# Two stages of layer 1 without GpSimd's drain, their semaphores shared, and their loads moved from SyncE to ScalarE

## The chip, the cores and the metric

One core of one Trainium2 chip runs the whole program. The metric is the device time of one execution in microseconds, the median of the runs shown. Lower is better.

## The reference, cut to what matters

The program is a two-layer network over 12,500 nodes (rows) of 256 channels and 200,000 edges. The changed part is the linear attention of layer 1, `_L1_mix_ref`, beside which the source rows of the graph part `_L1_gnn_ref` are collected. The kernel computes in float32.

```
q = (x @ Wq + bq)...; k = (x @ Wk + bk)...; v = (x @ Wv + bv)...
q_phi, k_phi = _phi(q), _phi(k)          # _phi(x) = where(x > 0, x + 1, exp(x))
kv = einsum('blhd,blhe->bhde', k_phi, v)  # summed over all rows
k_sum = k_phi.sum(axis=1)
z = 1.0 / (einsum('blhd,bhd->blh', q_phi, k_sum) + 1e-06)
out = einsum('blhd,bhde,blh->blhe', q_phi, kv, z) @ Wo + bo
x = _layernorm(x + out, ln1_g, ln1_b)
ff = relu(x @ W1 + b1) @ W2 + b2
x = _layernorm(x + ff, ln2_g, ln2_b)
```

Because `kv` is a sum over all rows, the work has two passes over the rows: `context1` forms `kv` and `k_sum`, and `mix1` does all the rest.

## The kernel before

Every stage is a `phase`: it allocates its semaphores and buffers, opens a `Block` in which each engine has its own program, ends with the block's barrier of all engines, clears its semaphores and meets at one more barrier (line 123). The two stages here, `context1` and `mix1`, lie inside an outer phase "rows1" that has its own clearing and barrier.

The rows are taken in 50 groups of 256 (`GROUPS`, each of two tiles of 128). Beside this work GpSimd gathers, with one indirect DMA for 128 edges, the source row of each edge: 1,563 gathers, packed in 196 *lots* of 8 (the last has 3). A ring of four lots in SBUF takes them (`RowLots`, `LOT_SLOTS`). SyncE stores each lot when it has landed, in two DMAs: the whole lot to DRAM (line 2115) and five columns of every row to another place in SBUF (line 2117). GpSimd may reuse a slot when both stores of the lot four before have landed (`stored`). So GpSimd waits for SyncE's stores, and SyncE for GpSimd's gathers.

`context1`, group `gi`: SyncE loads the turned rows `xt` (line 2226) into one of two buffers when the group two before has been used, and then stores its share of 41 lots, each time waiting for the lot. TensorE forms keys and values (line 2257) and adds the group before to `ps_ctx` (line 2246). VectorE adds biases and forms `low` and `fk`; ScalarE takes the exponential; VectorE adds the two (`finish`). Between groups VectorE does `segments`: groups 5 to 8 need the edges' target nodes (`dst`), groups 9 to 12 are four long scans over `mixed`, the attention terms of all edges (3.1 MB). ScalarE issues the loads of `dst` and `mixed` at the stage's start (lines 2273 to 2277). GpSimd gathers lots 0 to 41.

`mix1`: SyncE issues 14 loads of weights (all through line 165), and TensorE and VectorE wait for all of them. Then, for group `gi`, SyncE loads `xt` (2433) and `xr` (2434), stores the result of group `gi - 2` when VectorE has `added` it (2426), waits until that has landed, loads `xx` (2438), and stores its share of the other lots: 154 lots over 50 groups, so three for most groups and four for some, and the last lot behind the last group. VectorE's program for a group is long and in a fixed order: `attention_part`, `norm_part`, `mlp_part` of the group before, `x1_part` (lines 2658 and 2660), `xx_part` (2654). TensorE waits for VectorE's `fq` (line 2476) and `at` (2486). GpSimd gathers lots 42 to 195.

## Time and profile before

| | us |
|---|---|
| median of 3 runs | 7475.46 |
| lowest and highest of them | 7473.19, 7583.15 |
| the profiled execution | 7478.22 |
| its span in the profile | 7476.4 |

The profiled execution is 2.8 us above the median, and its span is 1.8 us shorter than its own time. The program takes 108,422 instructions; the two stages of this change lie between 3078 and 5161 us of the span. Over the whole span TensorE is busy 81%, VectorE 51% and GpSimd 47%, but these shares are means over all stages, with different limits, so that the stages have to be read by themselves.

### The profile page before, as it was taken

What the parts mean: (1) busy time and instruction counts of PE and PEld (TensorE: products, weight loads), DVE (VectorE), ACT (ScalarE), POOL (GpSimd) and SP (SyncE); (2) the same over time, 40 slices, a digit from 0 to 9 for tenths busy, and PEclk for the clock granted to TensorE, in tenths of its full rate; (3) what the DMA queues carried; (4) which work ended last, traced back from release to release, by engine and by line L of the source; (5) the groups of instructions that cost most, each with busy time, mean ns of one, the idle gap of its engine ahead of it and who ended that gap; (6) DMA issues with size and microseconds to landing.
All of it is one profiled execution on the core that took longest, in us unless ns stands there. A gap on an engine that the chain in (4) does not pass through costs nothing. (4 is left out here: it accounts for less than half of the span.)

```text
span 7476.4 us, 108422 instructions
## 1 busy us (share of the span) xinstructions
PE 6039.4 (81%) x27723; PEld 4448.9 (60%) x27724; DVE 3811.6 (51%) x10174; ACT 2065.9 (28%) x4653; POOL 3537.0 (47%) x3672
## 2 busy tenths in 40 slices
PE   6697888888887999666788878785788888896399
PEld 5444556666565777433566666564566666675287
DVE  6111115676676444253455555556566666677700
ACT  3023441000012444211122222221123445665121
POOL 1777776777772111477777777773200000001411
PEclk8898888999998999788889998897899999998699
DMA  7877775666561211577777787784688888665610
GB/s 252 293 265 228 235 239 197 199 198 199 191 198 48 49 66 55 170 221 232 231 244 250 247 249 244 240 245 141 221 253 252 252 250 238 198 201 181 205 33 18
DMA packets 783095, 1482.74 MB, mean 198 GB/s; under 512 B 315406, under 2 KB 545363, under 8 KB 713344
## 3 DMA queue, kind: packets, MB, share of 16 engines
q1 hardware_dynamic: 531264, 945.83, 38.8%
q0 software_dynamic: 168160, 451.64, 20.8%
q10 hardware_dynamic: 83332, 81.34, 3.5%
q8 instruction: 142, 2.33, 0.1%
q14 instruction: 197, 1.61, 0.1%
HBM read 970.28 MB, written 508.94 MB: 198 GB/s over the span
## 5 line engine op out<-in xcount | busy, mean ns | idle before, releaser
L752 POOL DMA_INDIRECT rows_ring<-h_rows,src_idx x1660 | 1569.5, 946 | 639.4 <-issue 485.9
L2108 POOL DMA_INDIRECT x_sb<-xn_rows,src_tile x1563 | 1558.0, 997 | 507.6 <-issue 474.0
L2932 PE MATMUL sums_ps_sum<-x_sb,sums_weighted 128*125 x4124 | 973.5, 389 | 147.0 <-DVE sums_weighted L2896 105.9
L2932 PEld LDWEIGHTS sums_ps_sum<-x_sb,sums_weighted 128*125 128x125 f32 x4124 | 744.7, 187 | 375.7 <-issue 268.3
L2896 DVE SCALAR_TENSOR_TENSOR sums_weighted<-x_sb 128x125 f32 x2062 | 720.7, 350 | 392.8 <-PE sums_ps_sum L2932 285.3
L895 PE MATMUL agg_ps_sum<-rows_ring,agg_sel_w 128*128 128x257 f32 x1820 | 545.8, 444 | 149.3 <-DMA rows_ring<-h_rows,src_idx 140.9
L2862 POOL DMA_INDIRECT node_tops<-tops,last_edge x98 | 94.6, 966 | 984.8 <-DMA x_sb<-row_lots 973.8
L863 DVE TENSOR_SCALAR agg_sel_w<-agg_ps_spots,dst_item,w_item 128x128 f32<-128x128 f32 x1660 | 543.2, 403 | 0.0
L895 PEld LDWEIGHTS agg_ps_sum<-rows_ring,agg_sel_w 128*128 128x128 f32 x1820 | 292.0, 202 | 279.9 <-issue 188.7
L895 PE MATMUL agg_ps_sum<-agg_rows,agg_sel_w 128*128 128x257 f32 x1500 | 419.3, 422 | 10.7 <-issue 10.3
L861 DVE TENSOR_TENSOR agg_sel<-agg_ps_spots,dst_item 128x1280 bf16<-128x1280 f32 x166 | 247.6, 1492 | 327.6 <-PE agg_ps_sum L896 327.6
L2507 PE MATMUL mix_ps_h<-mix_x1t,mix_w 128*128 128x256 f32 x1600 | 392.4, 402 | 0.7 <-ACT mix_x1t L2569 0.7
L2966 ACT ACTIVATE sums_z<-sums_ps_sum 125x257 f32<-125x257 f32 x500 | 193.0, 386 | 716.1 <-PE sums_ps_sum L2932 645.5
L2516 PE MATMUL mix_ps_f<-mix_w,mix_ht 128*128 128x256 f32 x1600 | 372.1, 386 | 0.9 <-ACT mix_ht L2554 0.9
L2507 PEld LDWEIGHTS mix_ps_h<-mix_x1t,mix_w 128*128 128x128 f32 x1600 | 332.9, 208 | 56.8 <-ACT mix_x1t L2569 0.9
L1608 POOL DMA_INDIRECT dst_terms<-terms,first_edge x98 | 95.8, 978 | 527.2 <-ACT mlp_xn L1823 511.9
L2516 PEld LDWEIGHTS mix_ps_f<-mix_w,mix_ht 128*128 128x128 f32 x1600 | 295.7, 190 | 70.4 <-issue 32.8
L3288 POOL TENSOR_TENSOR x_sb<-x_sb,last_xn 128x512 f32 (+1 forms) x50 | 69.0, 1402 | 541.3 <-ACT last_xn L3270 541.3
L932 ACT ACTIVATE x_sb<-agg_ps_sum x99 | 38.0, 384 | 1011.9 <-PE agg_ps_sum L896 1011.9
L895 PEld LDWEIGHTS agg_ps_sum<-agg_rows,agg_sel_w 128*128 128x128 f32 x1500 | 226.4, 191 | 104.5 <-issue 18.8
L896 PE MATMUL agg_ps_sum<-ones_bf,agg_sel 128*128 128x1 bf16 x1660 | 280.0, 169 | 0.0
L2257 PE MATMUL ctx_ps_kv<-ctx_wkv,ctx_xt 128*128 128x512 f32 x400 | 228.9, 726 | 23.0 <-DMA ctx_xt<-xn_turned 23.0
(705 smaller groups left out, 10559.1 us busy)
## 6 DMA issues: line engine op xcount, KB each, us to landing
row_lots<-x_sb SPq DMA_DIRECT2D x195, 1048.0 KB
x_sb<-row_lots SPq DMA_DIRECT2D x195, 1048.0 KB
edge_rows<-rows_ring SPq DMA_DIRECT2D x75, 1290.0 KB
agg_rows<-edge_rows SPq DMA_DIRECT2D x75, 1290.0 KB
fin_z<-sums SPq DMA_DIRECT2D x97, 642.5 KB, 3.8
sums<-sums_z ACTq DMA_DIRECT2D x500, 112.4 KB, 5.5
rows_ring<-h_rows,src_idx POOLq DMA_INDIRECT x1660, 2.8
ctx_xt<-xn_turned SPq DMA_DIRECT2D x100, 256.0 KB
```

Source lines behind the costliest of these rows:

```text
L752: return pool.indirect_dma_start(self.ring[:, item // LOT_ROWS % LOT_RING, item % LOT_ROWS, :], None, self.table, bass.IndirectOffsetOnAxi ...
L861: dve.tensor_tensor(sel[:, u, :, :], places, dst, ALU.is_equal)
L863: op = dve.tensor_scalar(sel_w[:, u, j, :], spots[:, :], g.dst_item[:, at + j:at + j + 1], g.w_item[:, at + j:at + j + 1], ALU.is_equal, A ...
L895: pe.matmul(ps[:, bass.ds(off, W)], sel_w[:, u, j, :], tiles[:, j, 0:W], start=False, stop=False, skip_group_check=True)
L896: pe.matmul(ps[:, bass.ds(off + W, 1)], sel[:, u, j, :], g.ones_bf[:, 0:1], start=False, stop=False, skip_group_check=True).then_inc(item_ ...
L2108: pool.indirect_dma_start(self.ring[:, s, i, :], None, g.xn_rows, bass.IndirectOffsetOnAxis(g.src_tile[:, tile:tile + 1], 0)).then_inc(sel ...
L2257: mm = pe.matmul(ps[u][j][:, :], chunk(xt, u, c, j), wkv[:, c, :], start=(c == 0), stop=(c == KC - 1))
L2507: mm = pe.matmul(ps_h[i][:, m % 2, :], w1[:, c, m * P:(m + 1) * P], x1t[:, c, :], start=(c == 0), stop=(c == KC - 1))
L2516: pe.matmul(ps_f[:, j, :], ht[:, m, j * P:(j + 1) * P], w2[:, m, :], start=(m == 0), stop=False)
L2896: dve.scalar_tensor_tensor(weighted[:, s + j, :, :], nodes[:, bass.ds(base, SET)].unsqueeze(2).to_broadcast([P, SET, WEIGHTS]), flat_cols[ ...
L2932: pe.matmul(ps[0:M, bass.ds(bank, SW)], weighted[:, s + j, :, :].rearrange("p n w -> p (n w)"), rows[:, bass.ds(off, SW)], start=False, st ...
L2966: act.activation(z[0:M, w, :], ps[0:M, u * BANK:u * BANK + SW], ACT.Copy).then_inc(sum_kept, 1)
```

## The change

1. `stage` takes the place of `phase` for the two stages: their semaphores are put on the outer phase's list and are cleared once, at its end. The clearing and the barrier behind `context1`, and those behind `mix1`, go; the outer ones stay.
2. Both blocks end with `no_gpsimd_drain=True`: GpSimd's drain is left out, and the barrier is of semaphores alone.
3. In `context1` SyncE loads the weights and the first two groups and from then on only stores lots. ScalarE, between its wait for `low` and its exponential, loads the group two ahead. It issues the loads of `dst` in group 1, and the load of `mixed` in four pieces in groups 3 to 6.
4. GpSimd gathers 43 lots in `context1`, not 42. SyncE stores 41 there, as before.
5. In `mix1` ScalarE issues the 14 loads of weights, SyncE none. 152 lots are spread over the 50 groups, and three follow behind the last group.
6. `ln1_b` is added to the bias `b2`, which TensorE adds in line 2517, by one short operation at the start. So `x1_part` has one operation of VectorE instead of two.

```diff
+def stage(whole, name):
+    with ExitStack() as ctx:
+        yield Phase(whole.nc, ctx, name, whole.sems)
...
+END_LOTS = 2
+TERM_LOADS = 4
...
-    with phase(nc, "ctx1") as ph:
+    with stage(whole, "ctx1") as ph:
...
-        with nc.Block() as block:
+        with nc.Block(no_gpsimd_drain=True) as block:
...
-                for gi in range(GROUPS):
-                    if gi >= 2:
-                        sp.wait_ge(used, gi - 1)
-                    sp.dma_start(xt[:, gi % 2, :], g.xn_turned[gi, :, :]).then_inc(loaded[gi % 2], 16)
-                    for lot in range(share(gi, CTX_LOTS - 1), share(gi + 1, CTX_LOTS - 1)):
-                        lots.store(sp, g, lot)
+                for gi in range(2):
+                    sp.dma_start(xt[:, gi, :], g.xn_turned[gi, :, :]).then_inc(loaded[gi], 16)
+                for lot in range(CTX_LOTS - 1):
+                    lots.store(sp, g, lot)
...
-                lots.gather(pool, g, 0, CTX_LOTS)
+                lots.gather(pool, g, 0, CTX_LOTS + 1)
...
+                for gi in range(GROUPS):
+                    u = gi % 2
+                    act.wait_ge(low_ready, gi + 1)
+                    if gi + 2 < GROUPS:
+                        act.wait_ge(used, gi + 1)
+                        act.dma_start(xt[:, u, :], g.xn_turned[gi + 2, :, :]).then_inc(loaded[u], 16)
+                    if gi == 1:
+                        load_targets()
+                    if 3 <= gi < 3 + TERM_LOADS:
+                        part = slice(cut[gi - 3], cut[gi - 2])
+                        act.dma_start(flat_mixed[:, part], flat_terms[:, part]).then_inc(ad_loaded, 16)
+                    if gi >= 2:
+                        act.wait_ge(keys_ready, gi - 1)
...
-                        dve.wait_ge(ad_loaded, 16)
+                        dve.wait_ge(ad_loaded, 16 * TERM_LOADS)
...
-                    for lot in range(share(gi, ROW_LOTS - CTX_LOTS), share(gi + 1, ROW_LOTS - CTX_LOTS)):
+                    for lot in range(share(gi, BETWEEN), share(gi + 1, BETWEEN)):
                         lots.store(sp, g, CTX_LOTS - 1 + lot)
-                lots.store(sp, g, ROW_LOTS - 1)
+                for lot in range(CTX_LOTS - 1 + BETWEEN, ROW_LOTS):
+                    lots.store(sp, g, lot)
...
-                lots.gather(pool, g, CTX_LOTS, ROW_LOTS)
+                lots.gather(pool, g, CTX_LOTS + 1, ROW_LOTS)
...
-                pe.wait_ge(w_ready, 1)
+                pe.wait_ge(w_ready, 2)
...
+                dve.tensor_tensor(vec[:, 1, :], vec[:, 1, :], vec[:, 2, :], ALU.add).then_inc(w_ready, 1)
...
-                    dve.tensor_tensor(x1[:, :, :], x1[:, :, :], gain(x1, 1), ALU.add).then_inc(step, 1)
-                    dve.wait_ge(step, n.up())
```

In the diff `BETWEEN` is `ROW_LOTS - CTX_LOTS - END_LOTS`, 152, and `cut` divides the terms into four equal parts.

## Rows read from the trace of the kernel before

**Rows 1.** Line 2108, the gathers: ns min/median/max, first and last start; idle us, times.

```profile
L2108 POOL DMA_INDIRECT x_sb<-xn_rows,src_tile x1563: 947/953/4297, 3078.4 to 5142.4; - x196
...
  issue: 474.0, 1554
```

**Rows 2.** Timeline of GpSimd: start us, duration us, engine, line, operation, idle before.

```profile
3130.30 0.95 POOL L2108 DMA_INDIRECT x_sb<-xn_rows,src_tile  x1 [11.61 <-DMA x_sb<-x_sb]
...
3559.65 0.95 POOL L2108 DMA_INDIRECT x_sb<-xn_rows,src_tile  x1 [16.14 <-POOLq L123]
...
3654.70 0.95 POOL L2108 DMA_INDIRECT x_sb<-xn_rows,src_tile  x1 [3.19 <-DMA x_sb<-x_sb]
```

**Rows 3.** Queue instructions at the ends of the blocks of context1 (2218) and mix1 (2412).

```profile
L2218 POOLq DRAIN  x1: 19070/19070/19070, 3528.4 to 3528.4; - x1
...
L2218 DVEq DRAIN  x1: 498/498/498, 3557.7 to 3557.7; - x1
...
L2412 POOLq DRAIN  x1: 23988/23988/23988, 5127.4 to 5127.4; - x1
```

**Rows 4.** Timeline of TensorE in context1: keys and values of groups 0, 3 and 49.

```profile
3095.29 5.50 PE L2257 MATMUL ctx_ps_kv<-ctx_wkv,ctx_xt 128*128 128x512 f32 x8 [3.07 <-DMA ctx_xt<-xn_turned]
...
3142.21 4.15 PE L2257 MATMUL ctx_ps_kv<-ctx_wkv,ctx_xt 128*128 128x512 f32 x8
...
3545.93 5.29 PE L2257 MATMUL ctx_ps_kv<-ctx_wkv,ctx_xt 128*128 128x512 f32 x8
```

**Rows 5.** Windows of core 0: start:end length, busy us by engine, clock, DMA share, GB/s.

```profile
3078.00:3142.00 64.00, 21.75 (x43) 10.41 (x44) 9.79 (x24) 4.00 (x7) 39.77 (x42) 0.63 0.88 238
3142.00:3546.00 404.00, 256.72 (x742) 126.70 (x742) 173.59 (x391) 41.73 (x92) 311.92 (x295) 0.89 0.75 230
3559.00:3594.00 35.00, 10.94 (x41) 9.73 (x42) 3.49 (x7) 1.69 (x2) 26.12 (x28) 0.56 0.97 315
```

**Rows 6.** Timeline around the start of mix1: SyncE's first load, TensorE's first work.

```profile
3559.00 0.40 SPq L165 DMA_DIRECT2D mix_wq<-in_L_mix_Wq_dram  x1
...
3578.51 6.99 PE L2458 MATMUL mix_ps_q<-mix_be,mix_w 128*128 128x1 f32 x32 [21.50 <-DMA mix_ln<-in_L_mix_ln_b_dram]
```

**Rows 7.** Timeline of SyncE in mix1: the results of groups 0 and 1.

```profile
3644.78 0.37 SPq L2426 DMA_DIRECT2D mixed_rows<-mix_xx  x1
...
3675.89 0.37 SPq L2426 DMA_DIRECT2D mixed_rows<-mix_xx  x1
```

**Rows 8.** Timelines of VectorE, TensorE and GpSimd: one turn of a group in mix1.

```profile
3676.50 0.69 DVE L2660 TENSOR_TENSOR mix_x<-mix_x,mix_ln 128x512 f32<-128x512 f32 x1
...
3680.61 1.22 PE L2476 MATMUL mix_ps_n<-mix_fq,rows_kv 128*128 128x256 f32 x2 [4.68 <-DVE mix_fq L2615]
...
4105.56 1.34 POOL L2108 DMA_INDIRECT x_sb<-xn_rows,src_tile  x1 [0.30 <-issue]
```

**Rows 9.** Timeline of the end of mix1: SyncE, and VectorE's last operation.

```profile
5100.80 1.47 SPq L2433 DMA_DIRECT2D mix_xt<-xn_turned  x1
...
5148.35 0.34 SPq L2115 DMA_DIRECT2D row_lots<-x_sb  x1
...
5156.53 0.69 DVE L2650 TENSOR_TENSOR mix_xx<-mix_xx,mix_r 128x512 f32<-128x512 f32 x1
...
5160.90 0.32 SPq L2708 DMA_DIRECT2D att_dst<-dstP  x1
```

**Rows 10.** Timelines: one scan of context1 and the gather beside it.

```profile
3203.07 3.62 DVE L2314 TENSOR_TENSOR_SCAN x_sb<-ctx_same,ctx_mixed 121x1664 f32<-121x1664 bf16 x1
3203.16 4.29 POOL L2108 DMA_INDIRECT x_sb<-xn_rows,src_tile  x1 [0.30 <-issue]
```

**Rows 11.** Timeline of context1: a load of xt, and VectorE's and TensorE's steps around it.

```profile
3480.33 0.33 SPq L2226 DMA_DIRECT2D ctx_xt<-xn_turned  x1
...
3481.79 0.62 DVE L2346 TENSOR_SCALAR ctx_low<-ctx_kb 128x512 f32<-128x512 f32 x1
...
3494.06 3.60 PE L2257 MATMUL ctx_ps_kv<-ctx_wkv,ctx_xt 128*128 128x512 f32 x8
```

More of the change, by code:

```diff
@@ L2188, in share, with context1 @@
     return gi * count // GROUPS
-def context1(nc, g, lots):
-    with phase(nc, "ctx1") as ph:
+def context1(nc, whole, g, lots):
+    with stage(whole, "ctx1") as ph:
         loaded, used = [ph.sem("loaded0"), ph.sem("loaded1")], ph.sem("used")
@@ L2271, in _ @@
             def _(act):
-                act.wait_ge(dst_preset, 1)
-                act.dma_start(dst[:, 1:E + 1], by_run(g.dstP)).then_inc(dst_loaded, 16)
-                with nc.allow_non_contiguous_dma(reason="the edges beside each run"):
-                    act.dma_start(dst[1:RUNS, 0:1], by_run(g.dstP)[0:RUNS - 1, E - 1:E]).then_inc(dst_loaded, 16)
-                    act.dma_start(dst[0:RUNS - 1, E + 1:E + 2], by_run(g.dstP)[1:RUNS, 0:1]).then_inc(dst_loaded, 16)
-                act.dma_start(mixed[:, :, :].rearrange("q j h -> q (j h)"), g.dst_terms.rearrange("(q j) h -> q (j h)", q=RUNS)).then_inc(ad_loaded, 16)
@@ L2278, in body @@
-                def body(k, first):
-                    for u in range(2):
-                        gi = 2 * k + u
-                        act.wait_ge(low_ready, gi + 1)
-                        if not first:
-                            act.wait_ge(keys_ready, gi - 1)
-                        for j in range(GROUP):
-                            op = act.activation(ex[:, u, j, :], low[:, u, j, :], ACT.Exp, bias=col(g.maskbias, gi * GROUP + j))
-                        op.then_inc(exp_ready, 1)
@@ L2288, in _, with load_targets @@
-                peeled(act, PAIRS, body)
+                def load_targets():
+                    act.wait_ge(dst_preset, 1)
+                    act.dma_start(dst[:, 1:E + 1], by_run(g.dstP)).then_inc(dst_loaded, 16)
+                    with nc.allow_non_contiguous_dma(reason="the edges beside each run"):
+                        act.dma_start(dst[1:RUNS, 0:1], by_run(g.dstP)[0:RUNS - 1, E - 1:E]).then_inc(dst_loaded, 16)
+                        act.dma_start(dst[0:RUNS - 1, E + 1:E + 2], by_run(g.dstP)[1:RUNS, 0:1]).then_inc(dst_loaded, 16)
@@ new lines, in _ @@
+                flat_mixed = mixed[:, :, :].rearrange("q j h -> q (j h)")
+                flat_terms = g.dst_terms.rearrange("(q j) h -> q (j h)", q=RUNS)
+                cut = [RUN_EDGES * GAT_HEADS * i // TERM_LOADS for i in range(TERM_LOADS + 1)]
+                for gi in range(GROUPS):
[11 more added lines that the diff above has]
+                        act.wait_ge(keys_ready, gi - 1)
+                    for j in range(GROUP):
+                        op = act.activation(ex[:, u, j, :], low[:, u, j, :], ACT.Exp, bias=col(g.maskbias, gi * GROUP + j))
+                    op.then_inc(exp_ready, 1)
@@ L2361, in _, with mix1 @@
                     dve.tensor_scalar(g.ks[:, c, :], g.same_head[:, :], ksum[:, c:c + 1], None, ALU.mult)
-def mix1(nc, g, lots):
+def mix1(nc, whole, g, lots):
     M = FF // P
-    with phase(nc, "mix1") as ph:
+    with stage(whole, "mix1") as ph:
         S = ph.sem
@@ L2388, in mix1 @@
         be1 = ph.sb("be1", [P, KC])
-        vec = ph.sb("vec", [1, 2, C])
-        ln = ph.sb("ln", [P, 4, C])
+        vec = ph.sb("vec", [1, 3, C])
+        ln = ph.sb("ln", [P, 3, C])
         qb = ph.sb("qb", [P, KC, ROWS])
@@ L2644, in mlp_part @@
                     dve.wait_ge(step, n.up())
[L2645 removed]
+                    dve.tensor_tensor(r[:, :, :], r[:, :, :], gain(r, 1), ALU.mult).then_inc(step, 1)
                     dve.wait_ge(step, n.up())
[L2647 removed]
+                    dve.tensor_tensor(r[:, :, :], r[:, :, :], gain(r, 2), ALU.add).then_inc(step, 1)
                     dve.wait_ge(step, n.up())
@@ L3678, in graph_steps @@
                     g.ks = ph.sb("ks", [P, KC, P])
-                    context1(nc, g, lots)
-                    mix1(nc, g, lots)
+                    context1(nc, ph, g, lots)
+                    mix1(nc, ph, g, lots)
                 attention(nc, g)
```

28 lines of the change are left out of this document (14 added, 14 removed).

## The prediction

> **What bounds the kernel now.** I first read the idle times of the line that runs through both stages, GpSimd's gathers. Their median is 0.953 us, and the issue between two takes 474.0 / 1554 = 0.305 us, so one every 1.258 us [rows 1]. All 1,563 back to back would take 1966 us; from the first start to the last they take 5142.4 - 3078.4 = 2064 us. So GpSimd is the bound of this stretch, with some 98 us of slack, and the whole effect of the change has to lie in that slack and in what follows the last gather. Then the timeline of GpSimd, for where the 98 us are [rows 2]: 11.6 us at 3130 waiting for a slot's store, 16.1 us between the stages, 3.2 us at 3654.7, and the rest in lengthened gathers. Then I asked what sets each of the three waits.
>
> The wait between the stages is not GpSimd's drain. That drain began at 3528.4 and took 19.07 us, so it ended at 3547.5; VectorE's ended at 3558.2 [rows 3]. At the end of mix1 the drain ended at 5151.4, before VectorE's last operation at 5157.2 [rows 3, 9]. Both drains were over before the slowest engine came. Taking them away is worth nothing by itself, and is worth something only if the compute gets earlier.
>
> The compute of context1 set that barrier. TensorE starts group 3 at 3142.21 and group 49 at 3545.93, 46 groups at 8.78 us. Groups 0 to 2 took 46.9 us in place of 26.3: 20.6 us lost at the start, with a first start at 3095.3 after waiting for loads [rows 4]. There the DMA engines were 88% busy against 75% later [rows 5]; the 3.1 MB of terms and 0.8 MB of targets were issued at the very start and share the engines with the gathers, the weights and the first two groups. The 11.6 us wait is the same congestion: the first lot landed late and was stored late.
>
> **The change, part by part.**
>
> *Start of context1.* The weights and two groups (1.3 MB) now have only the gathers beside them. The last weight landed at 3091 before; I take a first start at 3090, 5.3 us earlier (between 0 and 8), and groups 1 and 2 at the steady 8.78 us, which gives the 20.6 us. The 3.9 MB return in groups 1 to 6. They are over the 0.75 of steady load; the engines have shown 0.97 with 315 GB/s, against 230 GB/s in steady state [rows 5]. 85 GB/s spare moves 3.9 MB in 46 us, and the loads lie over some 50 us and are needed in groups 5 and 9. The group loads queue behind pieces of 0.8 MB on the same queue, so I charge 4 us (0 to 20) of waiting. Net 22 us: the barrier, which let SyncE go on at 3559.0 [rows 6], comes at 3537.
>
> *GpSimd in context1.* The 11.3 us beyond a usual step go. 336 gathers took 465.1 us to their end, 422.7 of it steps, so 31.1 us are left, most of it from the scans. A scan is 3.62 us and the gather beside it 4.29 us where the median is 0.95 [rows 1, 10]; the scans stay. 344 gathers then end at 3078.4 + 432.8 + 31.1 = 3542.3. Its queue reached the drain 15 us before the last gather was over [rows 2, 3], so without a drain GpSimd's arrival at the barrier should not be late, and it runs on over the barrier. By itself it would start gather 408 (lot 51) after 64 more steps, at about 3624.
>
> [...]
>
> *Start of mix1, the gate.* Lot 51 needs the slot of lot 47, and SyncE stores lot 47 only behind the result of group 0, 3644.8; that is why GpSimd waited until 3654.7 [rows 2, 7]. From the stage's start this is 3654.7 - 3559.0 = 95.7 us of compute. Counted from 3537 it is 3632.7, later than GpSimd's own 3624: the gate moves with the barrier, and GpSimd waits longer at it (8 in place of 3 us). The 14 loads of weights took 19.5 us to TensorE's start [rows 6], with the engines 97% busy [rows 5], so they are bound by bytes, and moving them to ScalarE's queue does not make them shorter. But SyncE now puts three group loads and a lot of 1 MB beside them. I charge 2 us, between -3 and 11 (2.9 MB of other loads and stores at 267 GB/s, if all of them went first). Taking one VectorE operation out of group 0 returns 0.7. Gate at 3634.0, 20.7 us earlier.
>
> [...]
>
> *The rest of mix1.* The results of groups 0 and 1 are 31.1 us apart while SyncE did not wait for gathers [rows 7], and a group of three lots takes 24 x 1.258 = 30.2 us plus about 0.6 of lengthening. Gathers and compute are nearly equal. The compute's period is VectorE's: TensorE waits 4.68 us for `fq`, because VectorE is in `x1_part` until then [rows 8]. The change takes 0.69 us of that away, so the period falls to about 30.4, and 152 lots in place of 154 take another 0.4 us from a group's gathers. The compute stays ahead, GpSimd is not stopped again, and 1,154 steps at the present (5142.4 - 3654.7) / 1154 = 1.289 us follow. The removed operation also no longer lengthens a gather (1.34 us beside these operations, against 0.95 [rows 8]); of about 0.7 us in a group, for six such operations, one sixth: 50 x 0.1, with small waits 4 us in all (0 to 8). The new short operation on `vec` costs 0.3 us once, ahead of a weight scaling of 1.5 us.
>
> *The end.* The next stage began 18.5 us after the last gather's start: the lot stored at 5148.4, VectorE done at 5157.2, then the store's landing and the barriers [rows 1, 9]. The last group's load was issued 41.6 us ahead of the last gather; now it stands two lots, 20 us, earlier, so the compute is done some 5 us before the last gather ends, and the lots become the tail. The same 5.9 us to the store, 2 us of issue, 4 us of landing (2 to 10) and 1.1 us of barrier are 13 us, a gain of 5.5 (0 to 8.5). The clearing and barrier left out are worth 0.6 us at each place, one of them in the 22 us, one here.
>
> Sum: 20.7 + 4 + 5.5 = 30.2 us. Against the profiled execution's 7478.2 us this gives 7448, and against the median, 2.8 us lower, 7445.
>
> **The rivals.**
>
> *A. GpSimd's arrival is in order.* If the barrier's semaphore waits for its last gather, the barrier can't come before 3543, and 6 us go: 7451. For: nothing shows where a queue stands without a drain. Against: the drain was reached 15 us early [rows 3].
>
> *B. The weights come late.* The upper bound above, 11 in place of 2 us: 7454. For: 97% busy engines [rows 5].
>
> *C. Nothing of it arrives.* The congestion only moves from the start to groups 3 to 8, with 20 us of waits for `xt` (16 more than charged), and the weights come late as in B (9 more): 30.2 - 16 - 9 = 5 us, 7470. For: the bytes are the same. Against: the terms are needed only in group 9.
>
> *D. More.* The gate gives way (weights earlier by 3 us and first start at 3088), GpSimd runs to its own 3624 (30.7 us), plus 8 and 8.5: 47 us, 7428. Against: the compute of group 0 is a chain that nothing shortens.
>
> *E. Slower, the group load on ScalarE.* SyncE issued it at the moment TensorE was done, 3480.33, 13.7 us ahead of its use at 3494.06 [rows 11]; ScalarE issues it only after VectorE's `low` [rows 11], some 2 us later, in front of its exponential. If a load takes longer than the 11.7 us left, each of 48 groups waits. The change turns slower from 30.2 / 48 = 0.63 us a group, that is from a landing of 12.3 us; at 13 us it costs 62 us at the barrier, and the gate moves with it: 7478 + 32, and 7507 for the median. For: the first loads took longer than that (group 0's, issued ahead of the first gathers' landing, held TensorE until 3095 [rows 4]). Against: those stood in the congestion, and no group after 3 waited before.
>
> *F. The change doesn't do what it says*: the drain is no part of any gain, by the rows above. If it were (a drain holding up the DMAs of GpSimd), its end ahead of the others would be hard to explain; in C and D this is covered.
>
> **How the numbers follow.** My forecast 0.52; A 0.13, B 0.12, C 0.09, D 0.09, E 0.05. The likeliest time is 7445. The range reaches from 7432, most of the way to D, to 7464, past A and B and a part of the way to C, and leaves out the ends of C and D and all of E. 2%, about what a measurement of this kernel can tell from no change, is 150 us: more than the 98 us of slack and the tail together, so faster by over 2% has 0.005, slower by over 2% (E with landings above 15 us) 0.01, and within 2% the rest.
>
> **What would show it.** The first group at 3090 and the fourth by 3120, no wait of 11 us at the gathers, GpSimd's gap between the stages below 2 us in place of 16.1, SyncE's first step of mix1 at about 3537, a wait of 6 to 10 us at lot 51, the removed line gone, results 30.2 to 30.9 us apart, and 12 to 14 us from the last gather to the next stage. A wait for `ctx_xt` in every group shows E; a gap in front of the first gather of mix1 shows that the compute did not get earlier; a first TensorE step of mix1 over 25 us behind SyncE's shows B. I am wrong if a stage outside these two moves by more than a few microseconds.

## The result, and the profile after

The changed kernel takes 7424.65 us (median of 4 runs, 7420.53 to 7430.52) against 7474.32 for the kernel before on the same chip: ratio 0.9936, 95% interval 0.9924 to 0.9948, about 50 us less. One of the four executions of before, 7583.15 us, was in the slower state and is left out of the ratio. Two repeats gave 0.9945 each (e2 and e16 below). The forecast was 7445, with a range down to 7432, so the gain was under-estimated by 20 us and the time lies below the range. Its profiled execution took 7422.0 us with a span of 7420.3, 56.2 us less than that of before; the medians are 6.5 us nearer because the profile of before was 3.9 us above its median and this one 2.6 below.

GpSimd's gathers, line 2115 now (first line), and below it GpSimd's timeline around the barrier between the stages and at lot 51:

```profile
L2115 POOL DMA_INDIRECT x_sb<-xn_rows,src_tile x1563: 947/953/4295, 3079.9 to 5110.2; - x196
...
  issue: 475.2, 1558
```

```profile
3541.60 0.95 POOL L2115 DMA_INDIRECT x_sb<-xn_rows,src_tile  x1 [0.30 <-issue]
3542.85 0.95 POOL L2115 DMA_INDIRECT x_sb<-xn_rows,src_tile  x1 [0.30 <-issue]
...
3630.56 0.95 POOL L2115 DMA_INDIRECT x_sb<-xn_rows,src_tile  x1 [4.32 <-DMA x_sb<-x_sb]
```

From first to last start they take 2030.3 us in place of 2064 [rows 1]. The wait of 11.6 us at the start is gone and there is no gap between the stages: the gathers at 3541.60 and 3542.85, the last of context1's 344 and the first of mix1's in program order, are the usual 1.25 us apart, where a wait of 16.1 us stood [rows 2]. The scans still lengthen gathers (the longest is 4.295 us, as before [rows 1, 10]).

The ends of the two blocks, queue instructions (ns, then first and last start):

```profile
L2227 POOLq EVENT_SEMAPHORE  x2: 17/17/17, 3527.5 to 3527.6; - x2
...
L2227 DVEq DRAIN  x1: 498/498/498, 3526.8 to 3526.8; - x1
```

TensorE's timeline in context1 (groups 0 and 1 in one row, then 3 and 49) and at the start of mix1:

```profile
3087.68 10.05 PE L2264 MATMUL ctx_ps_kv<-ctx_wkv,ctx_xt 128*128 128x512 f32 x16
...
3111.53 4.87 PE L2264 MATMUL ctx_ps_kv<-ctx_wkv,ctx_xt 128*128 128x512 f32 x8
...
3515.63 3.60 PE L2264 MATMUL ctx_ps_kv<-ctx_wkv,ctx_xt 128*128 128x512 f32 x8
...
3554.50 1.66 PE L2469 MATMUL mix_ps_q<-mix_be,mix_w 128*128 128x1 f32 x7 [28.43 <-DMA mix_ln<-in_L_mix_ln_b_dram]
```

Groups 0 to 2 took 23.9 us (46.9 before), groups 3 to 49 the same 8.78 us each [rows 4]. GpSimd's semaphore instruction at 3527.5 comes 15 us ahead of the end, at 3542.5, of the gather that precedes it in the program.

The timelines of SyncE and ScalarE's queue at the start of mix1:

```profile
3527.71 0.34 SPq L2443 DMA_DIRECT2D mix_xt<-xn_turned  x1
...
3620.22 0.37 SPq L2436 DMA_DIRECT2D mixed_rows<-mix_xx  x1
...
3650.50 0.37 SPq L2436 DMA_DIRECT2D mixed_rows<-mix_xx  x1
```

```profile
3527.70 0.43 ACTq L172 DMA_DIRECT2D mix_wq<-in_L_mix_Wq_dram  x1
...
3530.42 5.07 ACTq L172 DMA_DIRECT2D mix_bq<-in_L_mix_bq_dram  x1
...
3537.44 7.57 ACTq L172 DMA_DIRECT2D mix_g<-in_L_mix_ln_g_dram  x1
```

The stage starts at 3527.7 in place of 3559.0, but TensorE gets its weights 26.8 us after that, not 19.5 [rows 6]. In the window of this stretch the DMA engines have no slack left, as before [rows 5] (columns as there):

```profile
3528.00:3563.00 35.00, 6.99 (x32) 6.90 (x32) 1.47 (x4) 0.00 (x0) 26.77 (x28) 0.50 1.02 317
```

The end of mix1 (last gather, VectorE's last operation, last result, next stage):

```profile
5110.19 0.95 POOL L2115 DMA_INDIRECT x_sb<-xn_rows,src_tile  x1 [0.30 <-issue]
...
5113.19 0.69 DVE L2671 TENSOR_TENSOR mix_xx<-mix_xx,mix_r 128x512 f32<-128x512 f32 x1
...
5116.43 1.16 SPq L2436 DMA_DIRECT2D mixed_rows<-mix_xx  x2
...
5120.94 0.32 SPq L2727 DMA_DIRECT2D att_dst<-dstP  x1
```

From the last gather to the next stage it is 10.75 us in place of 18.5 [rows 9].

**Where the 56 us are.** I cut both executions at SyncE's block-end instructions and at the gathers, and counted the two stages from the first gather, since that start itself moves by some microseconds from run to run (here 1.5 later). The barrier is 32.8 us earlier, the gate at lot 51 25.6, the last gather 33.7, the next stage 41.4. The other 17 us are in a stage that the change does not touch, `sums`, two stages on. Its block ends at 6325.5 and the one before it at 5216.0, 1109.5 us; before it was 6382.7 - 5256.0 = 1126.7 us. All other stages from context1 on are within 1 us of their old lengths. These are rows of before (first fence) and after (second): the block ends, ScalarE's copies of the sums with what it waited for (us, times), and the instruction queue in that stage (packets, MB):

```profile
L2705 SPq EVENT_SEMAPHORE  x1: 17/17/17, 5256.0 to 5256.0; - x1
...
L2848 SPq EVENT_SEMAPHORE  x1: 17/17/17, 6382.7 to 6382.7; - x1
...
L2966 ACT ACTIVATE sums_z<-sums_ps_sum x500: 385/386/389, 5320.5 to 6379.3; 125x257 f32<-125x257 f32 x167
...
  issue: 31.9, 71
...
q14 instruction: 67, 0.55, 0.2%
```

```profile
L2724 SPq EVENT_SEMAPHORE  x1: 17/17/17, 5216.0 to 5216.0; - x1
...
L2867 SPq EVENT_SEMAPHORE  x1: 17/17/17, 6325.5 to 6325.5; - x1
...
L2985 ACT ACTIVATE sums_z<-sums_ps_sum x500: 384/385/389, 5280.6 to 6321.8; 125x257 f32<-125x257 f32 x167
...
  issue: 13.4, 41
...
q14 instruction: 14, 0.11, 0.0%
```

From the first to the last of its 500 copies ScalarE takes 1041.2 us in place of 1058.8; it stands idle for no shown reason ("issue") 13.4 us in place of 31.9; and the queue that brings instructions moves 14 packets in place of 67 (the profile does not say for which engine). The experiments take up the two stages first and then the instructions.

### The profile page after: what moved, and what is told of

It is laid out like the page before. It is cut to its first block and busy times, and to the rows that moved or that the text cites. A ratio compares the mean times of both kernels' runs of the same rounds, so it can differ in the third digit from the quotient of the medians.

```text
span 7420.3 us, 108117 instructions
## 1 busy us (share of the span) xinstructions
PE 6067.1 (82%) x27723; PEld 4464.6 (60%) x27724; DVE 3771.2 (51%) x10125; ACT 2059.7 (28%) x4653; POOL 3528.7 (48%) x3672
## 5 line engine op out<-in xcount | busy, mean ns | idle before, releaser
L902 PE MATMUL agg_ps_sum<-agg_rows,agg_sel_w 128*128 128x257 f32 x1500 | 419.3, 422 | 10.8 <-issue 10.4
L2527 PE MATMUL mix_ps_f<-mix_w,mix_ht 128*128 128x256 f32 x1600 | 390.9, 400 | 0.9 <-ACT mix_ht L2574 0.9
L2487 PE MATMUL mix_ps_n<-mix_fq,rows_kv 128*128 128x256 f32 x200 | 106.7, 634 | 184.9 <-DVE mix_fq L2636 184.9
```

Of the source, the lines that this page charges most:

```text
L902: pe.matmul(ps[:, bass.ds(off, W)], sel_w[:, u, j, :], tiles[:, j, 0:W], start=False, stop=False, skip_group_check=True)
L2527: pe.matmul(ps_f[:, j, :], ht[:, m, j * P:(j + 1) * P], w2[:, m, :], start=(m == 0), stop=False)
```

## Experiments

Each run was timed against the kernel before on its own chip. A difference to the changed kernel is that of the two ratios times 7470 us, to 0.9936 and to 0.9945, and none under some 10 us is certain. The same code gave mix1 lengths of 1592.7, 1594.4 and 1603.4 us, from block end to block end, in three profiled executions of the changed kernel, so where I compare stages I look at events inside one stage.

**Both kernels again** (e1, e2, e16).

> The kernel before, unchanged, for its profile alone. Question: the stage of the per-node sums, whose code the change does not touch, took 17.2 us less in the profile after (1109.5 against 1126.7 us). Theory 'spread': that stage differs from execution to execution; here it lies anywhere between 1105 and 1130 us. Theory 'caused': the change makes it shorter; here it stays at 1124 to 1129 us. Stages context1 and mix1 repeat within 1 us (481.7 and 1601.4).

> The changed kernel, unchanged. Both theories: 48 to 52 us faster than before, context1 447 us and mix1 1595 us in the profile. 'Spread': the sums stage may come out at 1120 us or more. 'Caused': 1107 to 1112 us.

The kernel before: 7473.2 us, sums 1126.6, 67 packets. The changed one: 7428.3, ratio 0.9945 (0.993 to 0.996), sums 1108.0, 14 packets. The third, e16, took 7428.6 us, ratio 0.9945 (0.9932 to 0.9959), sums 1107.0, 14 packets. The difference of `sums` between these two programs comes back in every repeat, so it is no matter of one execution.

**The drain put back** (e3), everything else as changed:

```diff
-        with nc.Block(no_gpsimd_drain=True) as block:   # context1 and mix1
+        with nc.Block() as block:
```

> The changed kernel with GpSimd's drain back at the end of both blocks. My theory (the drain is worth nothing in the old order, but would now be the latest to arrive): GpSimd's last gather of context1 ends at about 3542.9, the drain some 4 us later, so the barrier moves from 3525 to about 3547, GpSimd's gap between the stages is about 5 us, the gate at lot 51 moves by 20 us; the whole is 20 to 24 us slower than the changed kernel. Rival (the drain is nothing in either order): within 3 us of the changed kernel.

7446.8 us, ratio 0.9964 (0.9951 to 0.9977): 14 to 21 us slower than the changed kernel (18.5 by the medians on the same chip). Queue rows of its two block ends, SyncE's first step of mix1, and the gate:

```profile
L2227 POOLq DRAIN  x1: 19713/19713/19713, 3520.4 to 3520.4; - x1
L2227 DVEq DRAIN  x1: 515/515/515, 3520.6 to 3520.6; - x1
...
L2428 POOLq DRAIN  x1: 22591/22591/22591, 5118.1 to 5118.1; - x1
...
L2428 SPq DRAIN  x1: 7/7/7, 5142.4 to 5142.4; - x1
```

```profile
3540.34 0.33 SPq L2443 DMA_DIRECT2D mix_xt<-xn_turned  x1
```

```profile
3649.19 0.95 POOL L2115 DMA_INDIRECT x_sb<-xn_rows,src_tile  x1 [25.49 <-DMA x_sb<-x_sb]
```

VectorE was done at 3521.1; the drain ended at 3540.1, and SyncE went on at 3540.34. So once the compute is early, the drain is the barrier, 19 us of it, and they all come back at the gate (a wait of 25.5 us); the weights, which took 32.4 us to TensorE's first work of mix1 and not 26.8, add 6 there. At the end of mix1 it ended at 5140.7, before SyncE's own last step at 5142.4: there it costs nothing even now.

**The drain alone taken out of the kernel before** (e4): the two keyword arguments and the shared clearing of semaphores, no other edit.

> The kernel before with only the ends of the two stages changed: no drain, semaphores cleared once by the outer phase; every load, lot and operation as before. My theory: 1 to 3 us faster than before (two clearings and barriers), the gap of GpSimd between the stages 15 us, as VectorE's end sets it. Rival (the drain holds up GpSimd or its transfers): 10 us or more faster.

7477.4 us, ratio 1.0007 (0.9998 to 1.0016): nothing, and the 1 to 3 us that I expected of the clearings did not show either. GpSimd still has a gap of 15.3 us at the barrier:

```profile
3560.36 0.95 POOL L2115 DMA_INDIRECT x_sb<-xn_rows,src_tile  x1 [15.30 <-POOLq L2225]
```

Together e3 and e4 say that the drain's part is worth nothing alone, and that the rest alone keeps only a part. From the first gather to the next stage e3 takes 2070.3 us, against 2082.5 before and 2041.0 in the changed kernel: 12 of the 41 us are left. In the whole time e3 is still 27 us faster than before by its ratio, since its `sums` is as short as the changed kernel's (1109.2 us, 14 packets).

**The terms and targets loaded at the start again** (e5), on ScalarE, ahead of its groups:

```diff
+                load_targets()
+                for i in range(TERM_LOADS):
+                    part = slice(cut[i], cut[i + 1])
+                    act.dma_start(flat_mixed[:, part], flat_terms[:, part]).then_inc(ad_loaded, 16)
                 for gi in range(GROUPS):
...
-                    if gi == 1:
-                        load_targets()
-                    if 3 <= gi < 3 + TERM_LOADS:
...
```

> The changed kernel, with the loads of dst and of the terms (still four pieces) issued by ScalarE at the very start of context1. My theory (the 3.9 MB in front cost the first groups and the first slot): groups 1 and 2 of context1 start some 20 us late in all, GpSimd waits about 11 us at gather 32, mix1 begins 18 to 25 us later and the gate at lot 51 with it; 15 to 25 us slower than the changed kernel. Rival (the gain of context1 came from SyncE's freedom to store, or from ScalarE's prompt loads, and not from the order of the loads): within 5 us of the changed kernel. The sums stage: if it hangs on the code or the buffers of mix1 or of ScalarE's unrolled program, it stays at 1108 to 1110 us.

7458.6 us, ratio 0.9976 (0.9966 to 0.9985): 23 to 30 us slower. The early wait is back, and the gate waits 23 us:

```profile
3126.86 0.95 POOL L2115 DMA_INDIRECT x_sb<-xn_rows,src_tile  x1 [8.03 <-DMA x_sb<-x_sb]
...
3657.33 0.95 POOL L2115 DMA_INDIRECT x_sb<-xn_rows,src_tile  x1 [23.44 <-DMA x_sb<-x_sb]
```

```profile
3093.23 9.76 PE L2264 MATMUL ctx_ps_kv<-ctx_wkv,ctx_xt 128*128 128x512 f32 x16 [0.54 <-DMA ctx_xt<-xn_turned]
...
3583.94 6.35 PE L2468 MATMUL mix_ps_q<-mix_be,mix_w 128*128 128x1 f32 x29 [34.12 <-DMA mix_ln<-in_L_mix_ln_b_dram]
```

SyncE started mix1 at 3551.35, 23.6 us later than in the changed kernel (24.8 counted from the first gather), which is the congestion at the start. The weights took 32.6 us from there, 6 more, so that the gate comes 27.9 us later in all. This is the largest single part of the change.

**The mix's weights back on SyncE** (e6), in front of its group loads; ScalarE issues none:

```diff
             def _(sp):
+                load_all(sp, w_loaded, [...])   # the same 14 loads
...
             def _(act):
-                load_all(act, w_loaded, [...])
```

> The changed kernel, with the 14 loads of mix1's weights issued by SyncE again, ahead of its group loads. My theory (side by side with the group loads and lot 41 the weights land 7 us later, 26.8 in place of 19.5 us after the stage's start, and this is lost at the gate): TensorE starts 19 to 21 us after the stage's start, the gate at lot 51 comes 4 to 6 us earlier, 4 to 6 us faster than the changed kernel. Rival (SyncE's freedom for 14 us at the start is worth more than the weights): 3 us slower or more.

Measured 7437.6 us, ratio 0.9944 (0.9926 to 0.9963), no better than the changed kernel, where 4 to 6 us had been expected. The start of mix1 did what was foretold: TensorE's first work came 20.2 us after the stage's start (3534.77 to 3554.92) in place of 26.8, and the gate had no wait. Whether the gathers gain by it is open: they took 2026.6 us from first to last here, against 2030.3, 2031.7 and 2041.6 in three executions of the changed kernel, and 2034.1 in e10, which has the same two stages as e6. What is plain is that `sums` was longer:

```profile
L2722 SPq EVENT_SEMAPHORE  x1: 17/17/17, 5218.8 to 5218.8; - x1
...
L2865 SPq EVENT_SEMAPHORE  x1: 17/17/17, 6347.8 to 6347.8; - x1
...
  issue: 49.0, 75
...
q14 instruction: 64, 0.52, 0.1%
```

1129.0 us and 64 packets, in a kernel that has all of the change but for where 14 loads are issued. That made the place of code the suspect: those loads stand in ScalarE's program, ahead of its loop in `sums`.

**Two additions of ln1_b again** (e7: the addition of `ln[:, 1, :]` in `x1_part` kept, as before, instead of the one on `vec`) **and 42 lots in context1** (e8: `lots.gather(pool, g, 0, CTX_LOTS)`, as before, instead of 43).

> The changed kernel with VectorE's second operation in x1_part back (the bias of the first norm is added there, not through b2). My theory (behind the gate GpSimd's gathers set the time; the operation only lengthens some of them): last gather minus gate 4 to 8 us longer, 4 to 8 us slower. Rival 1 (VectorE's period is the bound of mix1): 20 us or more slower. Rival 2: no difference, under 2 us. If the sums stage hangs on mix1's buffers (the ln buffer has four rows again) it returns to 1125 us.

> The changed kernel, with 42 lots gathered in context1 as before, the 43rd in mix1. My theory (without a drain GpSimd's queue runs ahead over the barrier, and the compute is done before GpSimd's last gather, so there is no gap to fill): within 2 us of the changed kernel, step at gather 336 the usual 1.26 us. Rival (the 43rd lot fills a gap): a gap of 2 to 10 us in front of gather 336, but a shorter wait at the gate.

e7: 7436.6 us, 0.9953 (0.9935 to 0.9971); the gate's wait is 7.5 us and a second wait of 3.2 us follows it. By ratio 6 to 13 us slower, which is within the uncertainty: not settled. e8: 7429.9 us, 0.9937 (0.9916 to 0.9958), no difference in time; the gap at the barrier is the usual 0.3 us there too, since the barrier comes ahead of the gathers' end with 42 as with 43.

**No lots behind the last group** (e9, `END_LOTS = 0`).

> The changed kernel with no lots kept behind the last group (the two 'lots behind the last group' go back to zero; all else stays). It prices the tail. The tail was 18.5 us before and is 10.75 us in the changed kernel, measured from the last gather to the next stage's first instruction. My theory (the last group's compute is what ends the stage, and two lots of 16 gathers let it finish beside them): without them the tail is again 15 to 20 us, and the last gather comes at the same distance from the first; the kernel is 5 to 8 us slower than the changed kernel, about 7432. Rival (the tail got shorter because GpSimd's drain no longer stands there, not because of the two lots): the tail stays near 11 us and the time near 7425.

7433.1 us, ratio 0.9957 (0.9943 to 0.9971), 9 to 16 us slower than the changed kernel. The end of its mix1:

```profile
5114.63 0.95 POOL L2115 DMA_INDIRECT x_sb<-xn_rows,src_tile  x1 [0.30 <-issue]
...
5128.95 0.69 DVE L2671 TENSOR_TENSOR mix_xx<-mix_xx,mix_r 128x512 f32<-128x512 f32 x1
...
5133.13 0.32 SPq L2727 DMA_DIRECT2D att_dst<-dstP  x1
```

18.50 us from the last gather to the next stage, to 0.01 us what it was before. So the whole gain of the tail, 7.7 us, is the two lots, and none of it the drain.

**ScalarE's loop moved by instructions that do nothing** (e10 to e15). The loop of `sums` is 362 instructions long in ScalarE's built program. Counted from the program's beginning, and modulo 256, its first one stands at slot 221 in the kernel before and at slot 157 in the changed one (219 in e4, 155 in e3, 143 in e6). A *slot* is such a place. The count modulo 256 was my choice, and the expectations below call 256 such places a block. No run shows such a block: they show that 192 and 448 more instructions, 256 apart, gave 18 and 20 packets (e11, e14), and a count modulo 128 would divide the six slots tried into good and bad ones as well. The edit, at a place where ScalarE is idle for 59 us; two such waits, long met, make one instruction (e11 has 384 of them and 108,614 instructions, the kernel before 108,422):

```diff
                 for u in range(BANKS):
                     seed((u + 1) % BANKS)
+                for _ in range(2 * N):
+                    act.wait_ge(begun, 1)
```

> The kernel with the mix's weights on SyncE (e6), with 14 instructions added to ScalarE's program that do nothing (waits that have long been met), at the start of the sums stage, where ScalarE is idle for some 25 us anyway. e6 had 14 fewer instructions in ScalarE's program ahead of the sums stage's loop than the changed kernel, its two stages were some 5 us shorter, and its sums stage was 20 us longer. My theory (the place of ScalarE's long loop in its program decides how often its instructions are fetched again): with the loop back at the changed kernel's place the sums stage takes 1108 to 1111 us again, the instruction queue carries about 14 packets in it instead of 64, and the kernel takes about 7419 us, the fastest of all. Rival (the sums stage was longer in e6 for a reason of its two stages, for instance what SyncE or the queues were left with): the sums stage stays at 1125 to 1129 us and the time at 7437.

> The kernel before, unchanged in context and mix, with 192 instructions that do nothing in ScalarE's program at the start of the sums stage, so that ScalarE's long loop begins at the same place of a 256-instruction block as in the changed kernel (slot 157 of a block instead of slot 221). My theory of the instruction fetch: the sums stage falls from 1126 to 1108 to 1111 us, its instruction packets from 67 to about 14, and the kernel takes 7456 to 7460 us, some 17 us less, with nothing of the change in it. Rival (the sums stage gained from the change itself): it stays at 1125 us or a little over, and the time at 7475 or above.

> The changed kernel with 62 instructions that do nothing in ScalarE's program at the start of the sums stage, which puts the long loop at slot 219 of a 256-instruction block, where the kernel without the drain alone had it (slot 221 in the kernel before). My theory of the instruction fetch: the sums stage goes from 1109 back to 1125 or 1127 us and its packets to 60 or more; the kernel takes about 7442 us, 17 us more than the changed kernel. That would also be the change's own effect: 33 us, near the 30 us that the prediction worked out. Rival (the change itself made the sums stage shorter): 1109 us and 7425.

> The changed kernel with 31 instructions that do nothing in ScalarE's program ahead of the sums stage's loop, which puts the loop's first instruction at slot 188 of a 256-instruction block and its last at slot 37 of the block after next. The loop is 362 instructions long. So far: start slots 157 and 155 (last instruction at slots 6 and 4) gave 14 to 18 instruction packets in the stage, start slots 221, 219 and 142 (last at 70, 68 and 247) gave 64 to 67. If whatever lies between 157 and 219 goes with 157, the packets stay at 14 and the time at the changed kernel's; if the good places are only a few slots wide, there are over 60 packets, and the stage is 8 to 17 us longer. [...] This run tells how lucky the changed kernel's place was.

> The kernel before with 448 instructions that do nothing in ScalarE's program at the start of the sums stage: one whole block of 256 more than the run with 192. Theory (only the place within a 256-instruction block counts): again 14 to 18 packets in the stage. The run with 192 gave a sums stage of 1117.9 us, between the kernel before's 1126.7 and the changed kernel's 1109; if place alone carries the difference, this one should come out at 1107 to 1115 and the time 10 to 17 us below the kernel before; if the place carries half and something else in the change the other half, the stage is 1117 to 1119 once more and the time 8 to 10 us below.

> The changed kernel with 64 instructions that do nothing, which puts the loop at slot 221, exactly the slot of the kernel before. The run with 62 of them had 65 packets and a sums stage of 1117.0 us, 8 more than the changed kernel and 9 less than the kernel before. If the place carries the whole difference: 60 or more packets, stage 1122 to 1128, time 13 to 18 us over the changed kernel on this chip. If it carries half: stage 1116 to 1118, 8 us over.

> The changed kernel once more, on the same chip as the three others, so that the place of the loop can be priced against it directly. Sums stage 1107 to 1111 us, 14 instruction packets in it, ratio to the kernel before 0.993 to 0.995.

In the table, "copies" is the time from the first to the last of ScalarE's 500 copies, from the row of that line. It leaves out the stage's start. The rows without a time are the runs told above.

| kernel | slot | packets | issue, us | copies, us | time, us | ratio (95%) |
|---|---|---|---|---|---|---|
| before, e1 | 221 | 67, 67 | 31.9, 32.0 | 1058.8, 1058.3 | 7474.3 | 1 |
| e4 | 219 | 66 | 34.2 | 1057.4 | | |
| e11, before + 192 | 157 | 18 | 11.6 | 1049.9 | 7454.3 | 0.9987 (0.9974 to 1.0) |
| e14, before + 448 | 157 | 20 | 13.1 | 1047.6 | 7456.6 | 0.9985 (0.9976 to 0.9994) |
| after, e2, e16 | 157 | 14, 14, 14 | 13.4, 18.0, 12.3 | 1041.2, 1040.2, 1039.1 | 7424.7, 7428.3, 7428.6 | 0.9936, 0.9945, 0.9945 |
| e3, e5, e7, e9 | 155 in e3, else 157 | 14, 14, 15, 14 | 14.6, 13.3, 18.8, 13.2 | 1041.0, 1041.1, 1041.0, 1039.3 | | |
| e8 | 157 | 14 | 17.5 | 1046.7 | | |
| e12, after + 62 | 219 | 65 | 32.5 | 1049.5 | 7428.0 | 0.9949 (0.9934 to 0.9963) |
| e15, after + 64 | 221 | 65 | 34.3 | 1053.6 | 7428.8 | 0.9944 (0.9931 to 0.9956) |
| e13, after + 31 | 188 | 64 | 48.5 | 1054.2 | 7434.3 | 0.9960 (0.9946 to 0.9974) |
| e6 | 143 | 64 | 49.0 | 1060.7 | 7437.6 | 0.9944 (0.9926 to 0.9963) |
| e10, e6 + 14 | 157 | 14 | 12.9 | 1038.0 | 7415.9 | 0.9933 (0.9919 to 0.9947) |

The rows of the two runs that go against their own parents, e11 and then e15:

```profile
L2968 ACT ACTIVATE sums_z<-sums_ps_sum x500: 385/386/389, 5314.4 to 6364.3; 125x257 f32<-125x257 f32 x167
...
  issue: 11.6, 38
...
q14 instruction: 18, 0.15, 0.0%
```

```profile
L2987 ACT ACTIVATE sums_z<-sums_ps_sum x500: 384/385/387, 5276.1 to 6329.7; 125x257 f32<-125x257 f32 x167
...
  issue: 34.3, 68
...
q14 instruction: 65, 0.53, 0.1%
```

The packets and ScalarE's unexplained idle time went where the slot said in all five runs that go to a slot seen before, in both directions, with nothing of the change added or taken; the sixth, e13, tried a new slot, 188, and found it a bad one. That the loop's place decides how often instructions are brought in is shown: 14 to 20 packets at slots 155 and 157, 64 to 67 at the four others. Its price in the stage is 9 to 11 us in the kernel before, 8 to 15 in the changed one and 23 in e6. e12 (1117.0 us) fits a price of half the 17.2 us, and e15 (1121.7) most of it. I put it at about half, and my first theory, that it was all of it, fell with e11 and e12.

In the time of the whole program it is less plain: 10 and 11 us for e11 and e14, 8 for e10 against e6, 3 to 10 for e12, and 0 and 11 for e15 and e13, with intervals of some 10 us to each side. e12 had been expected at 7442 us and took 7428.0, and e15 took what e16 took, 7428.8 and 7428.6. In the profile of e15 its mix1 was 10 us shorter than that of e16 and hid the 15 us of its sums. I take 8 us as the price in the total, and it is not settled better than to a factor of two.

**The other half** (e17, e18). With ScalarE's loop at the good slot the stage of the kernel before is still some 8 us longer than that of the changed one. The change also shifts the programs of the other engines: in `sums`, TensorE's by 2, VectorE's by 7 and SyncE's by 64 instructions. Both runs are e11 with more such instructions: 254 on TensorE and 249 on VectorE (which puts them 2 and 7 slots back, modulo 256), or 192 on SyncE.

> The kernel before with ScalarE's loop at the changed kernel's slot (192 instructions that do nothing, as before) and, new here, the sums stage's code of TensorE and of VectorE at the changed kernel's slots too (254 and 249 such instructions, while both engines have nothing to do). ScalarE's place alone left the stage at 1117.9 and 1115.7 us; the changed kernel's takes 1107 to 1109.5. Theory (the rest of the difference is in where the other two engines' long loops stand in their programs): 1107 to 1111 us here, and a time 15 to 19 us below the kernel before. Rival (something else): 1114 to 1118 us and 10 us below, as with ScalarE alone.

> The kernel before with ScalarE's loop at the changed kernel's slot and SyncE's code of the sums stage at the changed kernel's slot (192 instructions that do nothing, after its first loads), the other engines as before. [...] If SyncE's place carries the rest: 1107 to 1111 us.

e17, then e18, then e8, which bears on them:

```profile
L2972 ACT ACTIVATE sums_z<-sums_ps_sum x500: 384/385/388, 5316.9 to 6357.5; 125x257 f32<-125x257 f32 x167
```

```profile
L2970 ACT ACTIVATE sums_z<-sums_ps_sum x500: 385/386/388, 5317.3 to 6365.9; 125x257 f32<-125x257 f32 x167
```

```profile
L2985 ACT ACTIVATE sums_z<-sums_ps_sum x500: 384/385/388, 5285.4 to 6332.1; 125x257 f32<-125x257 f32 x167
```

With TensorE's and VectorE's code at the changed kernel's slots the copies take 1040.6 us, the changed kernel's own number; with SyncE's they take 1048.6, as with ScalarE's alone. (The stage of e17 is 1112.4 us, since the added instructions make its first copy 3.8 us later.) So in this one profiled execution the copies of the kernel before were as fast as those of the changed kernel, without any edit of what it computes or waits for.

That the places of these two engines' code are the reason is not shown, and three other runs speak against it. e8 has the code of `sums` of every engine at the changed kernel's place and 14 packets, and its copies took 1046.7 us, 5.5 to 7.6 us more than in the five other profiled executions with that code (e2, e5, e9, e16 and the changed kernel's first). In e7 VectorE's code stands 5 of the 7 instructions back towards the kernel before, and its copies took 1041.0 us. e4 has TensorE's code at the changed kernel's place, VectorE's where e7 has it and ScalarE's loop at slot 219, as e12, and its copies took 1057.4 us, as in the kernel before, and not e12's 1049.5. So a stage with ScalarE's loop at a good slot was seen at about 1040 and at about 1048 us of copies, and what decides between the two is open. The times, ratio 0.9992 (0.9983 to 1.0001) for e17 and 0.9990 (0.9981 to 0.9999) for e18, show nothing of e17's 8 us either, where 15 to 19 us below the kernel before had been expected.

**The best version** is e10, the changed kernel with the weights on SyncE and 14 instructions that do nothing: 7415.9 us (7415.0 to 7419.0). Beside it e12 and e9 took 7428.0 and 7433.1; the changed kernel itself was not timed in the same session, and the intervals of the ratios 0.9933 and 0.9936 to 0.9945 overlap, so that e10 is not shown to be faster than the changed kernel.

## Why the prediction was wrong

It was wrong in one assumption, and low in one term of its sum.

**The step that failed** is the first one: "the whole effect of the change has to lie in that slack and in what follows the last gather". 17 us of the profiled difference lie in a stage that shares no line with the change. The prediction said that it would be wrong if another stage moved by more than a few microseconds, and one did. About half of it is the place of ScalarE's loop in its program, as e10 to e15 show; the cause of the other half is open. The profile of before held the sign of it in two rows that I had not read as a cost: 67 instruction packets in a stage of 1126.7 us, and 31.9 us of idle "issue" on ScalarE.

**The term that was mis-sized** is the start of context1, forecast at 22 us and measured at 32.8. In the sum of the two stages, 41.4 us against 30.2, this is 10.8 more; the weights took back 5.3, and the rest of mix1 (4.1) and the tail (2.2) added to it. These 11 us alone would have brought the forecast from 7445 to about 7434, the low end of the range.

**The terms of the sum**, measured from the first gather in the profiled pair:

- *Start of context1*: forecast 22 us, measured 32.8. First keys and values came 9.1 us earlier counted from the first gather (forecast 5.3), groups 0 to 2 gave 23.1 (20.6), and the last group's end was 1.0 shorter. The 4 us charged for group loads queued behind the pieces of terms did not come: groups 3 to 49 keep 8.78 us. The mechanism was right (e5 takes it away and loses 23 to 30 us). Of the 10.8 us that were missing, 4 are a congestion that I charged and that did not come, 3.8 the earlier first start and 2.5 the first groups, which took 23.9 us where three at the steady pace take 26.3.
- *GpSimd over the barrier*: forecast 344 gathers ended at 3542.3; the next one started at 3542.85, 1.5 us of it the later start. Right. Rival A is refuted: the barrier opened at 3527.7, 15 us ahead of the end of context1's last gather.
- *The drain*: "worth nothing by itself, and is worth something only if the compute gets earlier": e4 and e3 show both halves, 0 and about 18 us. Right. I did not work out that with the drain kept the other edits would be left with 12 of the 41 us in the two stages.
- *The gate*: forecast 20.7, measured 25.6, and 24 to 27 in the repeats (21 to 25 if the second profile of before, e1, is taken as the base): 10.8 us more from the barrier and 5.3 less from the weights, which is within 0.6 of the difference. They came 7.3 us later after the stage's start, against a charge of 2 with a bound of 11. Rival B was the right mechanism at two thirds of its size, and e6 (20.2 us) shows that it is the order: there SyncE issued its first group load at 3549.34, behind the last load of weights and 14.6 us after the stage's start, where the changed kernel issued it at 3527.71, beside the first one (3527.70). So the second queue gained nothing, and 6.6 us were lost at TensorE's first work; the time of e6 does not tell the two apart.
- *The rest of mix1*: forecast 4 us, measured 8.1 in the pair, but 1479.6, 1482.6 and 1489.0 us from the gate to the last gather in three executions of the changed kernel against 1487.7 and 1485.8 in two of before. Results 30.3 us apart (forecast 30.2 to 30.9). Not told apart from 4, and not from nothing.
- *The tail*: forecast 5.5 (13 us left), measured 7.7 (10.75 left); e9 gives all of it to the two lots. The landing was mis-sized by 2 us: 4 were charged, an estimate that no row gave, and 2.1 passed from the issue of the last result (5117.6) to SyncE's block end (5119.7).

Two stages together: 30.2 forecast, 41.4 measured in the pair. With the 17.2 of `sums`, and 2.4 lost in the start and the later stages, that is 56.2. Without the 17.2 of `sums` the time would have been near 7442, inside the range, if the profiled pair is taken at its word. The timed runs set less on it: the kernel before gains 6 to 11 us by places alone (e11, e14, e17, e18), and the changed kernel with ScalarE's loop put back (e12, e15) takes 0.9949 and 0.9944 of before, which is 7436 and 7432 us here, at the low end of the range. So neither failure alone clearly carries the time out of the range; the two together do. *D* (a gain of 47 us, chance 0.09) came nearest in size, for other reasons: its gate did not give way. *C* and *E* did not happen: no group waits for `xt`.

## What to carry to other kernels

An edit moves code as well as work: where a stage far from the edit changes length, compare the instruction packets and the idle "issue" of its engines before looking for a mechanism in the edit. Compare it in several executions of each program, since one and the same code gave 1107 to 1115 us here. A barrier can have several things that hold it: without the drain alone nothing was gained (e4), and with it put back into the changed kernel 14 to 21 us were lost (e3). Remove the second one (here the drain) together with the first, and price them as one. Behind a stage start whose DMA engines are full (a share of 0.97 before and 1.02 in the changed kernel), put what the first step needs alone in front, in one queue, and everything else after it: TensorE then started 20.2 us after the stage's start and not 26.8 (e6), though no gain in the whole time was seen.

## What the runs showed of the hardware

**The place of ScalarE's loop in its program changed how often instructions were brought in, and the length of the stage.** The loop of `sums` is 362 instructions long. With its first one at slot 143 (e6), 188 (e13), 219 (e4, e12) or 221 (the kernel before, e1, e15) the instruction queue moved 64 to 67 packets in the stage, of 8 KB each (0.55 MB / 67); at 155 (e3) or 157 (the changed kernel, e10, e11, e14, e17, e18 and the others of the table) it moved 14 to 20. In the 11 turns of the loop, from the 41st copy to the 481st, they were 58 in the kernel before (5539.0 to 6358.4) and 8 in the changed one (5499.1 to 6301.2), 5.3 and 0.7 a turn. ScalarE's idle "issue" over the stage was 31.9 to 34.3 us at slots 219 and 221 and 48.5 to 49.0 us at 143 and 188, against 9.8 (e18) to 18.8 us (e7) at 155 and 157. By the pairs that differ in the place alone the stage was 9 and 11 us shorter at the good slot in the kernel before (e11 and e14, 1117.9 and 1115.7 us against 1126.7), 8 to 15 us longer at slots 219 and 221 in the changed one (e12 and e15, 1117.0 and 1121.7 us against 1107.0 to 1109.5), and 23 us longer in e6 than in e10 (1129.0 against 1105.6 us). Of the six slots tried the two good ones are 2 apart, and 12 before and 31 after them it was bad. Why these, no run here shows.

**Without a drain GpSimd passed a block's end while its gathers were still under way** (the changed kernel): its semaphore instruction stands at 3527.5, and the last earlier gather was over at 3542.5. With it (e3), the drain lasted until 3540.1 (19.7 us) with the compute done at 3521.1.

**Some loads held the queue that issued them.** With the DMA engines full (a share of 1.02 in the window 3528 to 3563 of the changed kernel), `mix_bq` and `mix_g`, bias and gain vectors of 1 KB, occupied ScalarE's queue for 5.07 and 7.57 us, and `mix_wq`, a matrix of 256 KB, 0.43 us. It is neither size nor layout alone: `mix_be`, a third such vector, took 0.50 us, and at the start of context1 in the kernel before a group load of 256 KB held SyncE's queue for 6.16 us (at 3113.26). The reason is open.
